# Moving the convolution's second half ahead of the sixth tile in a software-pipelined language-model tower

## The chip, the cores and the metric

The kernel runs on one core of one Trainium2 chip. The metric is the device time of the whole program in microseconds (us). Engines are named as in the profile: PE is the matrix engine (PEld its weight loads), ACT the scalar engine, DVE the vector engine, POOL the general-purpose engine, SP the engine that issues most transfers.

## The reference, cut to what matters

```python
def reference(x, wte, w1, b1, w2, b2, W, bias, A, Bf, coeffs, scales):
    # x: 16 sequences of 1024 token ids; vocabulary 1024, embedding 64
    h = tok(x, wte, w1, b1, w2, b2)
    h = h + attn(layernorm(h))
    h = h + ffn(layernorm(h), W, bias, A, Bf, coeffs, scales)
    return h

def tok(idx, wte, w1, b1, w2, b2):
    sh = shifted_indices(idx)              # the 16 last tokens at each position
    x = wte[sh] as (batch, t, 16 * 64)
    return tanh(x @ w1 + b1) @ w2 + b2     # (16, 1024, 1024)

def attn(x):                               # autocorrelation, the 6 best lags,
    ...                                    # softmax over them, rolled sums of x

def ffn(x, W, bias, A, Bf, coeffs, scales):
    out = einsum('bsd,od->bso', x, W) + bias
    upd = sum over 16 experts e of coeffs*scales * (x A_e^T) Bf_e^T
    return out + upd
```

The output is 16 x 1024 x 1024 float32, 67 MB. The sum over the 16 shifted embeddings times `w1` is a convolution over time. The kernel shows, by a certificate that it computes beside the work, that lag 0 takes the whole softmax for these inputs, so that the attention returns its own input; if the certificate failed, a general branch behind the main loop would compute every row (it isn't taken here).

## The kernel before, in words

One sequence of 1024 positions is one unit of work, and it passes through three stages: *front* (gather the embedding rows, transpose them, convolve, add `b1`, tanh), *mid* (transpose h, compute mean and variance of each position from moments, scale h), and *back* (the large product into 1024 output columns, in 8 tiles of 128 positions, evicted and stored). A step runs the front of sequence a, the mid of sequence a-1 and the back of sequence a-2 together. `steps` (L294) unrolls steps 0 to 3, runs steps 4 to 15 in a loop that holds two steps, and unrolls steps 16 and 17. All three stages are active in steps 2 to 15, which makes fourteen steps.

Each engine has its own program with an order written out by hand, and engines are tied by semaphores alone. The order within one full step is this.

PE (L1238 to L1271): tile 0 and its rank terms; `transpose_h`, `moments_of(0)`; `transpose_rows`; tile 1; `moments_of(1)`; tiles 2 and 3 with their rank terms; `conv_half(0)`; tile 4 (`even_tile(2)`), `four_rank_terms(2)`, tile 5 (`odd_tile(2)`); `conv_half(1)`; `transpose_scaled`; tile 6 (`even_tile(3)`), `four_rank_terms(3)`, tile 7 (`odd_tile(3)`). A tile is six products of 512 columns (L1092), that is three terms of a high/low split for each of two halves of the columns. The four rank terms are the "strips": four matmuls of 8 rows each (L1118), which close an even tile and open the odd tile that follows, in all four banks of `o_ps`. A half of the convolution is eight products of L1183 and four of L1189, all into the one bank `conv_ps`. `conv_half(hh)` waits until DVE has added the half before it out of that bank (`shifts_added`, L1180). An even tile with its number q waits until tile 2q-2 is evicted by ACT and by DVE (L1105, L1106; for the first tile of a step this is tile 6 of the step before), and the strips wait for tile 2q-1 (L1114, L1115).

ACT: `tile_out` (L511) evicts the first 512 columns of every tile. Around the change its order is: `keep_h_hi` three times (L547); `keep_odd(0)` (L534), which copies the convolution's odd half out of the bank; tile 4; `take_tanh(0)` (L539); tile 5; `keep_odd(1)`; two casts of `u_hi` behind the transposes (L603); the cast of `xT` (L605); `take_tanh(1)`; tile 6; tile 7.

DVE: `tile_out` (L711) evicts the other 512 columns. Around the change: two `keep_h_lo` (L866, L869); `add_shifts(0)` (L790), which adds the two parts of the convolution's half; tile 4; tile 5; `scale_h` (L812 to L823, six operations), which needs `beta` from POOL (L443) and on which `transpose_scaled` waits; `add_shifts(1)`; two subtractions into `u_lo` (L900); tile 6; tile 7.

POOL gathers the next sequence's rows with eight indirect transfers a step (L403) and computes the inverse standard deviations (L431 to L443). SP stores the output in four pairs of tiles per step (L360), each of 1 MB, when both engines have evicted the pair; pair 2 is tiles 4 and 5, pair 3 is tiles 6 and 7.

Of the kernel before, what the change touches and what calls it, by code (L numbers as in the profile page):

```python
# [67 lines left out]
def tower_kernel(nc, ids, wte, w1, b1, w2, b2, wT, bias, aT, bfT, coeffs, scales,  # L68
                 ident, dft, idft, acf, lags, out, force_general=False):
    ctx = ExitStack()  # L70
    with ctx:
# [218 lines left out]
        def in_step(k, g, u):  # L290

            return isinstance(g, int) and 2 * g + u == k
# [184 lines left out]
        def _(act):  # L477
# [26 lines left out]
            def tile_out(c, pc, i):  # L504

                q = i // 2
                if i % 2 == 0:

                    ge(act, stored[q], 16 * c)
                act.wait_ge(o_done, NT * c + i + 1)  # L510
                nc.scalar.activation(obuf[:, q, i % 2, 0:512], o_ps[:, 2 * (i % 2), :], ACT.Identity,  # L511
                                     bias=mean_sb[pc][:, i:i + 1], scale=a_sb[pc][:, i:i + 1]).then_inc(oa_kept, 1)

            def step(g, u, front, mid, back):
# [14 lines left out]
                def keep_odd(hh):  # L529

                    act.wait_ge(conv_done, 2 * a + hh + 1)
                    ge(act, shifts_added, 2 * a + hh)
                    n = HALF - hh
                    nc.scalar.copy(odd[0:E, HALF * hh + 1:HALF * hh + 1 + n], conv_ps[E:P, 0:n]).then_inc(odd_kept, 1)  # L534
# [7 lines left out]
                def keep_h_hi(n):  # L542

                    act.wait_ge(tanh_done, 2 * b + 2)
                    dst, src = ((u_hi[pb][0:E, 0:HALF], hT[pb][0:E, 0:HALF]), (hT[pb][E:P, HALF:T].bitcast(F32R), hT[pb][E:P, 0:HALF]),
                                (u_hi[pb][0:E, HALF:T], hT[pb][E:P, 0:HALF]))[n]
                    nc.scalar.copy(dst, src).then_inc(h_hi_kept, 1)  # L547
# [41 lines left out]
                    take_tanh(0)  # L589
                if mid and not front:  # L590
                    keep_h_hi(1)
                if back:
                    tile_out(c, u, 5)
                if mid and not front:
                    keep_h_hi(2)
                if back and not front and not mid:
                    tile_out(c, u, 6)
                if front and not in_step(1, g, u):
                    keep_odd(1)
                if mid:  # L600
                    act.wait_ge(ut_done, b + 1)
# [48 lines left out]
        def _(dve):  # L650
# [75 lines left out]
            def least_gap():  # L726


                dve.wait_ge(acf_done, 1)
                nc.vector.reduce_max(verdict[0:1, 1:2], conv_ps[0:1, :], AX.X).then_inc(acf_kept, 1)  # L730
                dve.wait_ge(acf_kept, 1)
                nc.vector.scalar_tensor_tensor(verdict[0:1, 2:3], mix_ps[0:1, 3 * P:3 * P + 1], 1.0 - 1.0 / 512, verdict[0:1, 1:2],
                                               ALU.mult, ALU.subtract).then_inc(acf_kept, 1)
# [19 lines left out]
            def give_verdict():  # L753

                dve.wait_ge(v_pool, 1)
                nc.vector.scalar_tensor_tensor(verdict[0:1, 5:6], verdict[0:1, 0:1], 4.0 * L, verdict[0:1, 4:5], ALU.mult,
                                               ALU.add).then_inc(v_dve, 1)
                dve.wait_ge(v_dve, 2)
                nc.vector.tensor_scalar(verdict[0:1, 6:7], verdict[0:1, 2:3], 0.98, -2 * GAP * EPS, ALU.mult,
                                        ALU.add).then_inc(v_dve, 1)  # L760
                dve.wait_ge(v_dve, 3)
                nc.vector.tensor_tensor(verdict[0:1, 7:8], verdict[0:1, 5:6], verdict[0:1, 6:7], ALU.is_le).then_inc(v_dve, 1)
                dve.wait_ge(v_dve, 4)
                scale, shift = (0.0, 1.0) if force_general else (-1.0, 1.0)
                nc.vector.tensor_scalar(flag[:, :], verdict[0:1, 7:8], scale, shift, ALU.mult, ALU.add).then_inc(flag_set, 1)

            def step(g, u, front, mid, back):
# [42 lines left out]
                def scale_h():  # L810

                    dve.wait_ge(scal_step, 7 * b + 7)  # L812
                    nc.vector.tensor_tensor(bh_row, h_row[:, :, 0:E],
                                            beta[:, :].unsqueeze(2).to_broadcast([P, NT, E]), ALU.mult).then_inc(u_ready, 1)
                    nc.vector.reciprocal(inv_a[:, :], a_sb[pb][:, :]).then_inc(x_step, 1)
                    nc.vector.tensor_copy(x_row[:, :, :, 2:4], both(beta).unsqueeze(3).to_broadcast([P, NT, 2, 2])).then_inc(x_step, 1)
                    dve.wait_ge(x_step, 3 * b + 1)
                    nc.vector.tensor_copy(x_row[:, :, :, 5:7], both(inv_a).unsqueeze(3).to_broadcast([P, NT, 2, 2])).then_inc(x_step, 1)
                    dve.wait_ge(x_step, 3 * b + 2)
                    nc.vector.tensor_tensor(x_row[:, :, :, 4], both(beta), x_row[:, :, :, 2].bitcast(F32), ALU.subtract)  # L820
                    dve.wait_ge(x_step, 3 * b + 3)
                    nc.vector.tensor_tensor(x_row[:, :, :, 7], both(inv_a), x_row[:, :, :, 5].bitcast(F32),
                                            ALU.subtract).then_inc(x_ready, 1)  # L823
# [38 lines left out]
                def keep_h_lo(hh):  # L862

                    dve.wait_ge(h_hi_kept, 3 * b + 1 + hh)
                    if hh == 0:
                        nc.vector.tensor_tensor(u_lo[pb][0:E, 0:HALF], hT[pb][0:E, 0:HALF], u_hi[pb][0:E, 0:HALF].bitcast(F32),  # L866
                                                ALU.subtract).then_inc(h_lo_kept, 1)
                    else:
                        nc.vector.tensor_tensor(u_lo[pb][0:E, HALF:T], hT[pb][E:P, 0:HALF], hT[pb][E:P, HALF:T],  # L869
                                                ALU.subtract).then_inc(h_lo_kept, 1)  # L870
# [11 lines left out]
                if not front and not mid:  # L882
                    least_gap()
                    give_verdict()
                if mid and not front:
                    keep_h_lo(0)
                if back:
                    tile_out(c, u, 5)
                if mid and not front:
                    keep_h_lo(1)  # L890
                if mid and not in_step(1, g, u):
                    scale_h()
                if back and not front and not mid:
                    tile_out(c, u, 6)
                if front and not in_step(1, g, u):
                    add_shifts(1)
                if mid:
                    for odd_tiles in range(2):
# [109 lines left out]
        def _(pe):  # L1008
# [73 lines left out]
            def step(g, u, front, mid, back):  # L1082
# [26 lines left out]
                def four_rank_terms(q):  # L1109

                    if q == 0 and in_step(2, g, u):
                        pe.wait_ge(rows_in, 48)

                    ge(pe, oa_kept, NT * c + 2 * q)  # L1114
                    ge(pe, ov_kept, NT * c + 2 * q)  # L1115
                    for k in range(4):
                        rows = slice(XW * k, XW * k + NX)
                        ins = mm(o_ps[:, k, :], xT[u][rows, P * q:P * (q + 1)], extra[rows, 512 * (k % 2):512 * (k % 2 + 1)],  # L1118
                                 start=(k >= 2), stop=(k < 2))
                        if k == 1:  # L1120
                            ins.then_inc(o_done, 1)

                def odd_tile(q):

                    main_products(2 * q + 1).then_inc(o_done, 1)
# [46 lines left out]
                def conv_half(hh):  # L1172

                    if in_step(0, g, u) and hh == 0:
                        pe.wait_ge(shift_set, 2)
                        pe.wait_ge(pads_set, 2)
                        pe.wait_ge(pad_conv_kept, 1)
                    if hh == 0:
                        pe.wait_ge(et_lo_kept, 2 * a + 2)
                    ge(pe, shifts_added, 2 * a + hh)  # L1180
                    col = PAD + HALF * hh
                    for m in range(J // 2):
                        mm(conv_ps[:, :], shift_hi[:, 2 * m:2 * m + 2, :], et_hl[u][:, col - 2 * m:col - 2 * m + HALF],  # L1183
                           start=(m == 0), stop=False)
                    if hh == 0:
                        pe.wait_ge(et_top_kept, a + 1)
                        pe.wait_ge(et_back_kept, a + 1)
                    for m in range(J // 4):
                        last = mm(conv_ps[:, :], shift_lo[:, 2 * m:2 * m + 2, :], et_hh[u][:, col - 2 * m:col - 2 * m + HALF],  # L1189
                                  start=False, stop=(m == J // 4 - 1))  # L1190
                    last.then_inc(conv_done, 1)
# [64 lines left out]
                if back:  # L1256
                    even_tile(2)
                    four_rank_terms(2)
                    odd_tile(2)
                if back and not front:  # L1260
                    even_tile(3)
                    four_rank_terms(3)
                if front:
                    conv_half(1)
                if mid:
                    transpose_scaled()
                if back and front:
# [130 lines left out]
```

## Time and profile before

| | |
|---|---|
| Time, median of 3 runs | 404.94 us (403.8 to 409.43) |
| The profiled execution's own time | 404.97 us |
| Its span, first to last instruction | 403.1 us |
| Mean granted PE clock over the span | 0.987 |
| PE busy | 382.9 us, 95% of the span |
| DVE, ACT, POOL busy | 276.5, 246.3, 214.2 us |
| DMA | 79.86 MB, of which 67.12 MB written to memory |

The profile is of one execution. A row of the timeline gives start and duration in us, engine, line, operation, output and inputs by the program's names; in square brackets stands the engine's idle time before it and what ended it. PE's ends are modelled, so the starts of matmuls are the better measure of its pace. The chain of waits follows the work that ended last back through the program and lists it in order of time.

### The profile page before, as it was taken

Reading aid. Unit: us, or ns where it says so; the run is one execution under the profiler, and the core shown is the slowest. Engines: PE = TensorE matmul, PEld = TensorE weight load, DVE = VectorE, ACT = ScalarE, POOL = GpSimd, SP = SyncE. Lnnn points to the kernel's source line nnn. Section 1 sums busy time; section 2 is a strip of 40 time slices with the busy share of each in tenths; the row PEclk is TensorE's granted clock in tenths of the full one; section 3 lists DMA queues with packets and bytes.
Section 4 is the critical chain, followed back from the end, with each engine's and each line's share of the span. In section 5 each row is a group of like instructions: output and inputs, shape, how many; then the busy total and the mean of one; then the engine's idle time right before and its main releaser. Section 6 shows DMA issues by size and latency. Waiting matters only on the chain.

```text
span 403.1 us, 6527 instructions
## 1 busy us (share of the span) xinstructions
PE 382.9 (95%) x1908; PEld 278.7 (69%) x1908; DVE 276.5 (69%) x602; ACT 246.3 (61%) x362; POOL 214.2 (53%) x283
## 2 busy tenths in 40 slices
PE   2999699999999999999999999999999999999992
PEld 1554377777777777777777777777777777777661
DVE  2745438686777778686858677777858686866751
ACT  2524267676766675776667676667677666764641
POOL 6774626657374737466574737473856654412200
PEclk9999879999999999999999999999999999999998
DMA  8783005455565555555545556554565554555575
GB/s 212 238 329 118 5 17 210 161 228 179 215 227 212 196 179 213 201 211 199 230 143 228 202 218 224 195 208 163 213 217 213 182 229 149 212 204 208 211 312 213
DMA packets 27684, 79.86 MB, mean 198 GB/s; under 512 B 6186, under 2 KB 7482, under 8 KB 27668
## 3 DMA queue, kind: packets, MB, share of 16 engines
q1 hardware_dynamic: 22960, 75.18, 48.4%
q0 software_dynamic: 4096, 4.20, 4.8%
q10 hardware_dynamic: 612, 0.27, 0.4%
q8 instruction: 8, 0.13, 0.1%
q14 instruction: 8, 0.07, 0.1%
HBM read 12.40 MB, written 67.12 MB: 197 GB/s over the span
## 4 chain that ended last, share of the span: by engine, by line
PE 85%; POOL 5%; issue 3%; DMA 2%; DVE 2%; ACT 0%; DVEq 0%; POOLq 0%
PE o_ps L1092 46%; PE conv_ps L1183 14%; PE o_ps L1118 7%; PE conv_ps L1189 7%; POOL gathered L403 4%; PE sum_ps L1157 2%; PE sum_ps L1131 2%; PE et_ps L1137 2%; PE mix_ps L1169 2%; PE sum_ps L1169 2%; PE et_ps L1147 2%; DMA gathered<-in_wte,idx_now 1%; DMA ids_sb<-in_ids 1%; DVE obuf L711 1%; PE conv_ps L1077 0%
## 5 line engine op out<-in xcount | busy, mean ns | idle before, releaser
L403 POOL DMA_INDIRECT gathered<-in_wte,idx_now x128 | 127.4, 996 | 44.2 <-issue 34.4
L511 ACT ACTIVATE obuf<-o_ps,mean_sb,a_sb 128x512 f32<-128x512 f32 x128 | 99.7, 779 | 74.8 <-PE o_ps L1118 46.5
L711 DVE TENSOR_SCALAR obuf<-o_ps,a_sb,mean_sb 128x512 f32<-128x512 f32 x128 | 102.4, 809 | 57.6 <-PE o_ps L1092 33.1
L1092 PE MATMUL o_ps<-w_hi,u_hi 128*128 128x512 f32 x256 | 110.2, 430 | 0.0
L1092 PE MATMUL o_ps<-w_lo,u_hi 128*128 128x512 f32 x256 | 101.2, 395 | 0.0
L1092 PE MATMUL o_ps<-w_hi,u_lo 128*128 128x512 f32 x256 | 101.2, 395 | 0.0
L1183 PE MATMUL conv_ps<-et_hl,shift_hi 128*128 128x512 f32 x256 | 67.0, 405 | 0.0
L1092 PEld LDWEIGHTS o_ps<-w_hi,u_hi 128*128 128x128 f32 x256 | 48.1, 188 | 21.2 <-issue 12.3
L1183 PEld LDWEIGHTS conv_ps<-et_hl,shift_hi 128*128 128x128 f32 x256 | 49.2, 193 | 12.8 <-issue 1.1
L431 POOL TENSOR_SCALAR var_eps<-var 128x8 f32<-128x8 f32 x16 | 3.1, 196 | 100.8 <-DVE var L840 93.4
L1092 PEld LDWEIGHTS o_ps<-w_lo,u_hi 128*128 128x128 f32 x256 | 48.1, 188 | 11.5
L1092 PEld LDWEIGHTS o_ps<-w_hi,u_lo 128*128 128x128 f32 x256 | 48.3, 189 | 6.8
L534 ACT COPY odd<-conv_ps 64x512 f32<-64x512 f32 (+1 forms) x32 | 18.7, 584 | 40.7 <-PE conv_ps L1189 40.7
L790 DVE TENSOR_TENSOR hT<-conv_ps,odd 64x512 f32<-64x512 f32 x32 | 21.9, 683 | 28.1 <-ACT odd L534 27.6
L1189 PE MATMUL conv_ps<-et_hh,shift_lo 128*128 128x512 f32 x128 | 35.1, 396 | 0.0
L1118 PE MATMUL o_ps<-extra,xT 8*128 8x512 f32 x256 | 32.3, 495 | 0.1
L433 POOL TENSOR_TENSOR inv_std<-var_eps,minus_half 128x8 f32<-128x8 f32 x16 | 27.4, 1713 | 2.3 <-POOL var_eps L431 1.8
L1118 PEld LDWEIGHTS o_ps<-extra,xT 8*128 8x128 f32 x256 | 12.3, 181 | 23.6 <-issue 23.6
L1189 PEld LDWEIGHTS conv_ps<-et_hh,shift_lo 128*128 128x128 f32 x128 | 24.4, 190 | 5.7
L443 POOL TENSOR_TENSOR beta<-var_eps,minus_half 128x8 f32<-128x8 f32 x16 | 27.0, 1685 | 2.3 <-POOL var_eps L441 1.8
L539 ACT ACTIVATE hT<-hT,b_col 64x512 f32<-64x512 f32 x32 | 22.9, 716 | 6.9 <-DVE hT L790 6.6
L900 DVE TENSOR_TENSOR u_lo<-sum_ps,u_hi 64x512 fp32r<-64x512 f32 x32 | 22.1, 689 | 3.1 <-ACT u_hi L603 2.2
(132 smaller groups left out, 444.0 us busy)
## 6 DMA issues: line engine op xcount, KB each, us to landing
out<-obuf SPq DMA_DIRECT2D x63, 1024.0 KB, 4.0
h_all<-in_wT SPq DMA_DIRECT2D x4, 1024.0 KB, 6.5
gathered<-in_wte,idx_now POOLq DMA_INDIRECT x128
aT_sb<-in_aT SPq DMA_DIRECT2D x1, 1024.0 KB, 10.5
bfT_sb<-in_bfT SPq DMA_DIRECT2D x1, 1024.0 KB
obuf<-in_w SPq DMA_DIRECT2D x2, 256.0 KB
lagged<-xbar_twice SPq DMA_DIRECT2D x1, 512.0 KB
out<-obuf SPq DMA_DIRECT2D x1, 512.0 KB, 4.2
```

Source lines behind the costliest of these rows:

```text
L403: pool.indirect_dma_start(gathered[p][:, i, :], None, wte, bass.IndirectOffsetOnAxis(ap=idx_now[p][:, i:i + 1].bitcast(U32), axis=0),).the ...
L433: pool.tensor_tensor(inv_std[:, :], var_eps[:, :], minus_half[:, :], ALU.pow).then_inc(scal_step, 1)
L443: pool.tensor_tensor(beta[:, :], var2_eps[:, :], minus_half[:, :], ALU.pow).then_inc(scal_step, 1)
L511: nc.scalar.activation(obuf[:, q, i % 2, 0:512], o_ps[:, 2 * (i % 2), :], ACT.Identity, bias=mean_sb[pc][:, i:i + 1], scale=a_sb[pc][:, i: ...
L539: nc.scalar.activation(hT[u][rows, 0:HALF], hT[u][rows, 0:HALF], ACT.Tanh, bias=b1_col[rows, 0:1]).then_inc(tanh_done, 1)
L711: nc.vector.tensor_scalar(obuf[:, q, i % 2, 512:L], o_ps[:, 2 * (i % 2) + 1, :], a_sb[pc][:, i:i + 1], mean_sb[pc][:, i:i + 1], ALU.mult, ...
L790: nc.vector.tensor_tensor(hT[u][E * hh:E * hh + E, 0:HALF], conv_ps[0:E, :], odd[0:E, cols], ALU.add).then_inc(shifts_added, 1)
L900: nc.vector.tensor_tensor(tiles_of(u_lo[pb][E:P, :], odd_tiles), pair_bank(sum_ps, odd_tiles), tiles_of(u_hi[pb][E:P, :], odd_tiles).bitca ...
L1092: last = mm(o_ps[:, 2 * (i % 2) + n, :], lhsT, rhs[:, 512 * n:512 * (n + 1)], start=(i % 2 == 0 and f == 0), stop=(i % 2 == 1 and f == len ...
L1118: ins = mm(o_ps[:, k, :], xT[u][rows, P * q:P * (q + 1)], extra[rows, 512 * (k % 2):512 * (k % 2 + 1)], start=(k >= 2), stop=(k < 2))
L1183: mm(conv_ps[:, :], shift_hi[:, 2 * m:2 * m + 2, :], et_hl[u][:, col - 2 * m:col - 2 * m + HALF], start=(m == 0), stop=False)
L1189: last = mm(conv_ps[:, :], shift_lo[:, 2 * m:2 * m + 2, :], et_hh[u][:, col - 2 * m:col - 2 * m + HALF], start=False, stop=(m == J // 4 - 1))
```

## The change

In the fourteen full steps `conv_half(1)` is issued directly behind `four_rank_terms(2)`, ahead of `odd_tile(2)` (tile 5). ACT takes `keep_odd(1)` ahead of its eviction of tile 5, and DVE takes `scale_h` and `add_shifts(1)` ahead of its eviction of tile 5. Steps 0, 1, 16 and 17 keep their order. Nothing is added or removed, and no wait is changed.

```diff
@@ ACT
                 if mid and not front:
                     keep_h_hi(1)
+                if front and back:
+                    keep_odd(1)
                 if back:
                     tile_out(c, u, 5)
                 if mid and not front:
                     keep_h_hi(2)
                 if back and not front and not mid:
                     tile_out(c, u, 6)
-                if front and not in_step(1, g, u):
+                if front and not mid:
                     keep_odd(1)
@@ DVE
+                if mid and front and back:
+                    scale_h()
+                if front and back:
+                    add_shifts(1)
                 if mid and not front:
                     keep_h_lo(0)
                 if back:
                     tile_out(c, u, 5)
                 if mid and not front:
                     keep_h_lo(1)
-                if mid and not in_step(1, g, u):
+                if mid and not front:
                     scale_h()
                 if back and not front and not mid:
                     tile_out(c, u, 6)
-                if front and not in_step(1, g, u):
+                if front and not mid:
                     add_shifts(1)
@@ PE
                 if back:
                     even_tile(2)
                     four_rank_terms(2)
+                if front:
+                    conv_half(1)
+                if back:
                     odd_tile(2)
                 if back and not front:
                     even_tile(3)
                     four_rank_terms(3)
-                if front:
-                    conv_half(1)
                 if mid:
                     transpose_scaled()
```

## Rows read from the trace of the kernel before

**Rows 1.** The page: busy us, share of the span and instructions of each engine.
```profile
PE 382.9 (95%) x1908; PEld 278.7 (69%) x1908; DVE 276.5 (69%) x602; ACT 246.3 (61%) x362; POOL 214.2 (53%) x283
```

**Rows 2.** The waits, longest in total first (us in total, times, longest).
```profile
PEld o_ps L1092 <- ACT obuf L511: 2.1, 12, 0.2
```

**Rows 3.** The chain that ended last, in order of time, one full step (start us, us, what).
```profile
199.01 1.40 PE o_ps L1092 x6
200.41 0.43 PE o_ps L1118
200.84 1.60 PE o_ps L1092 x6
...
205.22 0.44 PE sum_ps L1131 x4
...
207.92 3.00 PE o_ps L1092 x12
...
211.36 0.59 PE sum_ps L1157 x4
```

**Rows 4.** Timeline: the sum of the convolution's first half, and PE's load behind the strips.
```profile
199.95 0.68 DVE L790 TENSOR_TENSOR hT<-conv_ps,odd 64x512 f32<-64x512 f32 x1
200.77 0.19 PEld L1092 LDWEIGHTS o_ps<-w_hi,u_hi 128*128 128x128 f32 x1 [0.24 <-issue]
```

**Rows 5.** Timeline of step 0: a second half that did wait for that sum.
```profile
24.38 0.68 DVE L790 TENSOR_TENSOR hT<-conv_ps,odd 64x512 f32<-64x512 f32 x1 [1.08 <-ACT odd L534]
25.11 1.75 PEld L1183 LDWEIGHTS conv_ps<-et_hl,shift_hi 128*128 128x128 f32 x8 [0.56 <-DVE hT L790]
```

**Rows 6.** Timeline: PE and ACT from tile 5 to the next step's first tile.
```profile
202.27 2.00 PE L1183 MATMUL conv_ps<-et_hl,shift_hi 128*128 128x512 f32 x8
202.47 0.78 ACT L511 ACTIVATE obuf<-o_ps,mean_sb,a_sb 128x512 f32<-128x512 f32 x1 [0.20 <-PE o_ps L1092]
205.05 0.60 PE L1131 MATMUL sum_ps<-ident_sb,u_rows 128*128 128x128 f32 x4
205.25 0.58 ACT L534 COPY odd<-conv_ps 64x511 f32<-64x511 f32 x1 [2.00 <-PE conv_ps L1189]
205.86 1.18 ACT L603 CAST u_hi<-sum_ps 64x512 fp32r<-64x512 f32 x2
...
208.42 0.78 ACT L511 ACTIVATE obuf<-o_ps,mean_sb,a_sb 128x512 f32<-128x512 f32 x1
209.25 0.19 PEld L1092 LDWEIGHTS o_ps<-w_hi,u_hi 128*128 128x128 f32 x1 [0.18 <-ACT obuf L511]
209.35 0.40 PE L1092 MATMUL o_ps<-w_hi,u_hi 128*128 128x512 f32 x1
```

**Rows 7.** Timeline: an eviction on ACT with a cast directly behind it.
```profile
196.27 0.78 ACT L511 ACTIVATE obuf<-o_ps,mean_sb,a_sb 128x512 f32<-128x512 f32 x1 [0.82 <-PE o_ps L1092]
196.95 0.61 ACT L547 CAST u_hi<-hT 64x512 fp32r<-64x512 f32 x1
```

**Rows 8.** Timeline: `beta` on POOL, and what DVE does around `scale_h`.
```profile
198.43 1.69 POOL L443 TENSOR_TENSOR beta<-var_eps,minus_half 128x8 f32<-128x8 f32 x1 [0.18 <-POOL var_eps L441]
200.88 0.81 DVE L711 TENSOR_SCALAR obuf<-o_ps,a_sb,mean_sb 128x512 f32<-128x512 f32 x1 [0.26 <-PE o_ps L1118]
203.20 0.68 DVE L813 TENSOR_TENSOR u_rows<-u_rows,beta 128x512 f32<-128x512 f32 x1
204.25 0.19 DVE L822 TENSOR_TENSOR x_row<-inv_a,x_row 128x16 fp32r<-128x16 f32 x1
```

**Rows 9.** A stretch: length, then busy us of PE, PEld, DVE, ACT, POOL, then PEclk, DMA share, GB/s.
```profile
207.60:210.40 2.80, 2.80 (x15) 2.02 (x14) 2.01 (x3) 2.33 (x4) 1.87 (x2) 1.00 0.10 25
```

**Rows 10.** Timeline: the step's last gather, and its consumer on PE.
```profile
206.27 0.95 POOL L403 DMA_INDIRECT gathered<-in_wte,idx_now  x1 [0.30 <-issue]
212.13 0.47 PEld L1147 LDWEIGHTS et_ps<-ident_sb,gathered 128*128 128x128 f32 x4
```

**Rows 11.** Timeline: a later step's first operation of `scale_h`.
```profile
334.67 0.74 DVE L813 TENSOR_TENSOR u_rows<-u_rows,beta 128x512 f32<-128x512 f32 x1
```

## The prediction

> **What bounds the kernel now.** I read the busy times first. PE is busy for 382.9 of 403.1 us, 95% of the span, and DVE and ACT for 69% and 61% [rows 1]. So in the fourteen full steps the time is the length of PE's programme plus whatever stall it gets, and the other engines count only where one of them releases PE late. I then read the chain in order of time through one full step [rows 3]. It stays on PE throughout. Six products of 512 columns take 1.40 us, which is 0.233 us each, wherever they follow other full products; behind the strips they take 1.60 us. The twelve products at 207.92 take 3.00 us, and 3.00 is just 1.60 + 1.40: the first six stand behind strips (tile 7), the second six are tile 0 of the next step. So there is no stall of PE in this step that a better order could remove.
>
> The list of waits shows the one place in the full steps where another engine nearly stops PE: twelve times a load of L1092 waited for ACT's eviction, 2.1 us in total [rows 2], that is 0.175 each. The timeline shows where this is [rows 6]: the load for tile 0 of the next step, at 209.25, starts 0.05 us after ACT's eviction of tile 6 has ended (208.42 + 0.78 = 209.20). Its product follows at 209.35, and that is in time, since the twelve products around it run without a gap (3.00, above). A load could go as soon as the product before has started, 0.23 earlier than its own product, at 209.12; this one had only 0.10. So the wait costs nothing now, but I take its reserve as used up. Those twelve places are the spot on which this change is decided.
>
> **The change part by part.** On PE nothing is added or removed, only the order strips, tile 5, convolution, transposes becomes strips, convolution, tile 5, transposes. The surcharge of 1.60 - 1.40 = 0.20 us behind the strips moves from tile 5 to the convolution. The chain shows such a surcharge also where something quite different follows the strips: four transposes take 0.59 behind strips and 0.44 behind the convolution, 0.15 more [rows 3]. So I take the sum of PE's work as unchanged, 0; the bounds are a gain of 0.05 (0.20 - 0.15) and, if the convolution behind strips cost nothing extra at all, a gain of 0.20 a step.
>
> *The wait of the second half for the first.* The convolution's second half may start only when DVE has added the first half out of the bank. The slot it now takes is that of tile 5, whose first load goes at 200.77; the sum in that step ends at 199.95 + 0.68 = 200.63 [rows 4]. How long PE takes to notice is shown in step 0, where a second half did wait: the sum ended at 24.38 + 0.68 = 25.06 and the load went at 25.11, 0.05 later [rows 5]. So the release is at 200.68 for a load at 200.77, and 0.09 us are to spare. In this step the sum's end and the load are 0.14 apart, and the engines' pattern repeats from step to step. The cost is 0; it is hidden by tile 4 and the strips (1.40 + 0.43 us), and without that cover each 0.1 us of lateness is 0.1 us of PE, in each of fourteen steps.
>
> *`scale_h` ahead of tile 5.* It needs `beta`, which POOL ends at 198.43 + 1.69 = 200.12. In the new order DVE gets to it when tile 4 is evicted, at 200.88 + 0.81 = 201.69, so `beta` is 1.6 us early. `scale_h` takes 204.25 + 0.19 - 203.20 = 1.24 us and would end near 202.9 instead of 204.4 [rows 8], while the transposes that wait for it come at 205.05 [rows 6]. The cost is 0. No one behind it on DVE is held: the convolution's second half now ends 1.4 us before the transposes, near 203.85, `keep_odd(1)` takes 0.58 and `add_shifts(1)` 0.68, so DVE is free for tile 5, ready at 205.25, with little over 0.1 us to spare. `take_tanh(1)`, which needs that sum, gets it earlier than now.
>
> *ACT's tail.* This is the part that costs. Let T be the first transpose. Now ACT begins `keep_odd(1)` at T + 0.20 (205.25 against 205.05), the release by the last convolution product, and from there it runs back to back through two casts, `xT`, the tanh and tile 6 [rows 6] (what is left out between 207.04 and 208.42 is the cast of `xT` and the tanh). In the new order the last thing ahead of the transposes is tile 5, so ACT begins the eviction of tile 5 at T + 0.20 (today it stands just so against the convolution that follows: 202.47 against 202.27). The instruction at the head of the tail is thus an eviction and no longer a copy, and the casts are queued behind it. By the full durations that is 0.78 - 0.58 = 0.20 us more. But ACT starts the next one before the last has ended: behind an eviction a cast starts after 196.95 - 196.27 = 0.68 us [rows 7], behind the copy after 205.86 - 205.25 = 0.61 [rows 6]. I take the starts, as they measure the engine's pace: the whole tail comes 0.07 us later, with 0.20 as the upper bound and 0 as the lower, should PE have some reserve left. Tile 6 then ends at 209.27 in this step's times, the load of tile 0 goes at 209.32, and since nothing is left to absorb it, tile 0 is 0.07 us late. It happens at the twelve places where the load already waits for ACT [rows 2]; behind step 15 tile 0 isn't first. That is 12 x 0.07 = 0.84 us, bounds 0 and 12 x 0.20 = 2.4 us.
>
> The Trainium skill, "TensorE: Matmul & The Clock Gate", section "Architectural detail: the array is 16× 32×32, not 1× 128×128", says that ACT and DVE take their queues strictly in order, while PE can pull loads of weights ahead of running products. The trace agrees with the first half as far as ACT's tail shows it [rows 6]; by the second half a late load could be absorbed and the cost would be 0, but the load at 209.25 did wait for its release, and I keep the 0.84.
>
> *DVE's tail* begins with tile 5 at T + 0.20 where `add_shifts(1)` stood at T + 0.82, so it is no later than now; it waits for ACT's first cast at T + 1.5, as now.
>
> *The stores.* Pair 2 is complete some 2.8 us later, near 206.1 instead of 203.3, and SP issues it then. Its traffic of about 4 us now falls into the stretch from 207.6 to 210.4, where the transfers use 0.10 of the engines' time [rows 9]; pair 3 follows at about 210.4. SP's queue has nothing else. The gathers on POOL's queue are the other thing that this touches: the last one of the step is issued by 207.2 and PE needs it at 212.13 [rows 10], so it has 4.9 us to land. The cost is 0.
>
> The sum: the profiled execution took 404.97 us, its span of 403.1 and 1.9 around it. 404.97 + 0.84 = 405.8 us. The median of the runs shown, 404.94, is the same within 0.03, so this stands for the median too.
>
> **The rivals.** *A: the second half waits for the first.* For it speaks the small reserve of 0.09 us, and that DVE comes to the sum by a long row of operations with hardly a pause. An operation of DVE is at times slower: the first one of `scale_h` took 0.74 in a later step, 0.06 above the 0.68 here [rows 8, 11]. Five such operations in the row would be 0.30, less 0.09 leaves 0.2 us a step: 14 x 0.2 = 2.9, so 408.7 us. Against it speaks that the list of waits has no line that grew out of such a spread, and that the change touches nothing ahead of the sum. It decides from 0.09 us of lateness on.
>
> *B: the store of pair 2 holds up the gathers.* It would have to make the last gather land later than 4.9 us behind its issue. If it were served only when the store is through (206.1 + 4.1 for the store, and as much again as a gather's own 0.95), it would be there near 211.2, still 0.9 early. Were it 1.0 us late after all, the price is 14 us, 419.8 us. The Trainium skill, "DMA: Bandwidth & Descriptors", section "Queues, rings and completion order", has each transfer engine take turns between its queues packet by packet; by that rule the gather gets its share beside the store and B doesn't occur. No row here shows a landing time of a gather.
>
> *C, on the other side: the convolution is cheaper behind the strips than tile 5.* The mechanism is the 0.20 us that PE loses at the strips' end. If it comes from the strips and the next product both writing `o_ps`, the convolution, which writes another bank, would escape it. That gives 14 x 0.20 = 2.8 us, so 405.8 - 2.8 = 403.0 us. It decides as soon as more than 0.06 us a step is saved, which outweighs the 0.84. Against it speak the transposes, which write another bank too and pay 0.15 [rows 3].
>
> *D: nothing happens.* ACT's 0.07 us is absorbed by PE and the time stays at 405.0 us. For it speaks that the starts of loads are read to 0.01 us and I can't see the real reserve of the product behind.
>
> **How the numbers follow.** The forecast has 0.58, D 0.18, A 0.12, C 0.09, B 0.03. The range should leave out no more than 0.2: it takes in the forecast with its bounds (405.0 to 407.4), D, A to its price of 408.7 and most of C, and I add some tenths for the spread of medians: 403.3 to 409.0 us. Two per cent, about what a measurement of this kernel tells from no change, is 8.1 us. Only B and a far stronger A pass it above (over 413.0), 0.03; nothing that I can price passes it below (under 396.8), 0.01; so 0.96 for no difference.
>
> **What the profile of the changed kernel would show.** If I'm right, PE's full step is 0.07 us longer than now and its load of tile 0 waits for ACT a little longer at the same places, near 0.25 us each; ACT runs from tile 5 through tile 6 without a pause; the first load of the second half shows no wait for L790; and the convolution's first products behind the strips carry the 0.2. For A there would be a row of waits of PE's load of L1183 for DVE's L790, fourteen times; for B a wait of the transposes L1147 for the gather; for C a full step that is shorter than now. I would be wrong in the main if the step came out shorter, or longer by over 0.2 us.

## The result and the profile after

| | before | after |
|---|---|---|
| Median of 8 runs each | 403.62 us | 407.09 us |
| Lowest and highest | 402.29, 409.43 | 404.90, 408.32 |
| Ratio after to before, 95% interval | | 1.0077 (1.0045 to 1.0108) |
| The profiled execution, its span | 404.97, 403.1 us | 408.32, 406.5 us |

The change made the kernel 0.8% slower, some 3.1 us by the ratio (403.62 x 0.0077), with 1.8 to 4.4 us by the interval. The highest time before, 409.43, is of a run in the kernel's slower state, and the ratio leaves it out. The forecast was 405.8 us, 0.84 over the 404.97 of the profiled execution.

Here is where the time went. The first view is the chain that ended last, in order of time, over one full step of the changed kernel (start us, us, what); L1098, L1124, L1189, L1195, L1137 and L1163 are the L1092, L1118, L1183, L1189, L1131 and L1157 of before.

```profile
202.34 0.43 PE o_ps L1124 x2
202.76 2.07 PE conv_ps L1189 x8
204.83 0.93 PE conv_ps L1195 x4
205.76 1.40 PE o_ps L1098 x6
207.16 0.44 PE sum_ps L1137 x4
...
209.43 0.44 PE o_ps L1124 x3
209.87 3.20 PE o_ps L1098 x12
213.07 0.43 PE o_ps L1124 x2
213.50 0.59 PE sum_ps L1163 x4
...
231.98 3.20 PE o_ps L1098 x12
```

Tile 5 behind the convolution now takes 1.40 where it took 1.60 behind the strips [rows 3], and the convolution's eight products take 2.07 where they take about 1.85 elsewhere, as the surcharge has moved to them. So these two cancel. The one piece that grew with nothing to set against it is the twelve products of tile 7 and tile 0, which take 3.20 against 3.00 [rows 3]. From 209.87 to 231.98 is a step, 22.11 us. The same piece of the kernel before recurs after 21.91 us:

```profile
229.83 3.01 PE o_ps L1092 x12
```

So a full step lost 0.20 us in one place; over eleven steps in a row the mean is 0.21 (22.12 from 99.24 to 342.56, against 21.91 from 98.37 to 339.38 before). The timeline of the changed kernel shows the releaser; these are ACT and PE's loads around that place.

```profile
205.80 0.58 ACT L534 COPY odd<-conv_ps 64x511 f32<-64x511 f32 x1 [1.60 <-PE conv_ps L1195]
207.20 0.78 ACT L511 ACTIVATE obuf<-o_ps,mean_sb,a_sb 128x512 f32<-128x512 f32 x1 [0.81 <-PE o_ps L1098]
208.00 1.19 ACT L605 CAST u_hi<-sum_ps 64x512 fp32r<-64x512 f32 x2
209.21 0.59 ACT L607 CAST xT<-et_ps 128x512 fp32r<-128x512 f32 x1
209.82 0.72 ACT L539 ACTIVATE hT<-hT,b_col 64x512 f32<-64x512 f32 x1
210.57 0.78 ACT L511 ACTIVATE obuf<-o_ps,mean_sb,a_sb 128x512 f32<-128x512 f32 x1
...
202.70 1.70 PEld L1189 LDWEIGHTS conv_ps<-et_hl,shift_hi 128*128 128x128 f32 x8 [0.24 <-DVE hT L792]
...
211.40 0.19 PEld L1098 LDWEIGHTS o_ps<-w_hi,u_hi 128*128 128x128 f32 x1 [0.38 <-ACT obuf L511]
```

ACT runs back to back from tile 5 (207.20) through tile 6 (210.57 + 0.78 = 211.35), and the load of tile 0 goes 0.05 later, at 211.40. Its idle time is 0.38 where it was 0.18 [rows 6]. DVE's eviction of tile 6, for which the load waits as well, was over earlier, at 210.06 + 0.81 = 210.87. Reckoned from the first transpose (207.00, against 205.05 before), the load comes at + 4.40 instead of + 4.20. The cause of the 0.20 is at the head of the tail: the first cast starts 0.80 us behind tile 5's start, not 0.68 as I had taken, where it started 0.61 behind the copy before. The list of waits sums it up:

```profile
PEld o_ps L1098 <- ACT obuf L511: 4.5, 12, 0.4
PEld conv_ps L1189 <- DVE hT L792: 4.0, 15, 0.6
```

The first line grew from 2.1 us [rows 2] by 2.4, twelve times 0.20. The second is new, and is a good example of a wait that costs nothing: behind strips every load sits idle for 0.24 us anyway [rows 4], so the line names a releaser (the sum ended at 201.86 + 0.68 = 202.54, the load went at 202.70, not 0.05 but 0.16 later) and 14 x 0.24 us make up most of it, but the load sits idle no longer than tile 5's load did in that slot. The list has no line in which PE waits for the gathers.

The profiled executions differ by 3.4 us in span. From the start of the transposes of step 2 (57.80 before, 58.40 after) to the end of tile 7 of step 15 (362.88 and 366.29) it is 305.1 against 307.9 us, 2.8 more; 0.6 us was already lost ahead of the first changed instruction, where the two programs are the same.

### The profile page after: what moved, and what is told of

Same layout as the page of the kernel before. It is cut to its first block, busy times and chain, and to the rows that moved or that the text cites. A ratio compares the mean times of both kernels' runs of the same rounds, so it can differ in the third digit from the quotient of the medians.

```text
span 406.5 us, 6527 instructions
## 1 busy us (share of the span) xinstructions
PE 384.4 (95%) x1908; PEld 278.2 (68%) x1908; DVE 276.0 (68%) x602; ACT 246.4 (61%) x362; POOL 212.7 (52%) x283
## 4 chain that ended last, share of the span: by engine, by line
PE 91%; DMA 4%; DVE 2%; SPq 1%; ACT 1%; issue 0%; DVEq 0%; ACTq 0%
PE o_ps L1098 45%; PE conv_ps L1189 15%; PE conv_ps L1195 7%; PE o_ps L1124 7%; DMA aT_sb<-in_aT 4%; PE o_ps L1030 3%; PE sum_ps L1163 2%; PE sum_ps L1137 2%; PE et_ps L1143 2%; PE sum_ps L1175 2%; PE mix_ps L1175 2%; PE et_ps L1153 2%; PE sum_ps L1036 1%; PE o_ps L1074 1%; DVE obuf L713 1%; PE conv_ps L1083 0%
## 5 line engine op out<-in xcount | busy, mean ns | idle before, releaser
L511 ACT ACTIVATE obuf<-o_ps,mean_sb,a_sb 128x512 f32<-128x512 f32 x128 | 99.7, 779 | 83.4 <-PE o_ps L1124 49.1
L403 POOL DMA_INDIRECT gathered<-in_wte,idx_now x128 | 125.9, 984 | 45.4 <-issue 35.6
L1098 PE MATMUL o_ps<-w_hi,u_hi 128*128 128x512 f32 x256 | 109.9, 429 | 0.1
L1098 PE MATMUL o_ps<-w_lo,u_hi 128*128 128x512 f32 x256 | 101.3, 396 | 0.0
L1098 PE MATMUL o_ps<-w_hi,u_lo 128*128 128x512 f32 x256 | 101.2, 395 | 0.0
L1189 PE MATMUL conv_ps<-et_hl,shift_hi 128*128 128x512 f32 x256 | 67.8, 407 | 0.0
L1098 PEld LDWEIGHTS o_ps<-w_hi,u_hi 128*128 128x128 f32 x256 | 48.1, 188 | 21.0 <-issue 9.1
L1189 PEld LDWEIGHTS conv_ps<-et_hl,shift_hi 128*128 128x128 f32 x256 | 47.7, 191 | 14.9 <-DVE hT L792 4.0
L1098 PEld LDWEIGHTS o_ps<-w_lo,u_hi 128*128 128x128 f32 x256 | 48.1, 188 | 11.6
L1098 PEld LDWEIGHTS o_ps<-w_hi,u_lo 128*128 128x128 f32 x256 | 48.3, 189 | 7.6
L1195 PE MATMUL conv_ps<-et_hh,shift_lo 128*128 128x512 f32 x128 | 35.0, 395 | 0.0
L1124 PE MATMUL o_ps<-extra,xT 8*128 8x512 f32 x256 | 32.3, 495 | 0.2 <-DVE obuf L713 0.2
L1124 PEld LDWEIGHTS o_ps<-extra,xT 8*128 8x128 f32 x256 | 12.3, 181 | 23.6 <-issue 23.6
L1195 PEld LDWEIGHTS conv_ps<-et_hh,shift_lo 128*128 128x128 f32 x128 | 24.1, 189 | 5.6
## 6 DMA issues: line engine op xcount, KB each, us to landing
bfT_sb<-in_bfT SPq DMA_DIRECT2D x1, 1024.0 KB, 12.4
```

What stands on the lines that cost most here:

```text
L403: pool.indirect_dma_start(gathered[p][:, i, :], None, wte, bass.IndirectOffsetOnAxis(ap=idx_now[p][:, i:i + 1].bitcast(U32), axis=0),).the ...
L1098: last = mm(o_ps[:, 2 * (i % 2) + n, :], lhsT, rhs[:, 512 * n:512 * (n + 1)], start=(i % 2 == 0 and f == 0), stop=(i % 2 == 1 and f == len ...
```

## The experiments

**Take the load off ACT's tail, in the kernel after and in the one before.** In both, the tanh of the second half goes behind tile 6.

```diff
-                if front:
+                if front and not back:
                     take_tanh(1)
                 if back and (front or mid):
                     tile_out(c, u, 6)
+                if front and back:
+                    take_tanh(1)
                 if back:
                     tile_out(c, u, 7)
```

On the changed kernel:

> The changed kernel, with ACT's tanh of the second half (0.72 us) taken behind its eviction of tile 6 instead of ahead of it, in the fourteen full steps. Theory 'ACT's tail sets PE back': tile 6 is out 0.75 us earlier, the load of tile 0 finds it done, the line PEld o_ps <- ACT obuf goes from 4.5 us to 0 and the twelve products take 3.00 again instead of 3.20; the full step is 21.91 us as before the change and the time is that of the kernel before (403.6, ratio 1.000). Rival 'the new order on PE or the late store of pair 2 costs by itself': the step stays at 22.1 and the ratio at 1.008.

Measured: 403.83 us (12 runs), ratio to the kernel before 0.9994 (0.997 to 1.0019). The chain over the same twelve products, and the one after it:

```profile
206.70 3.00 PE o_ps L1100 x12
...
228.63 2.99 PE o_ps L1100 x12
```

The step is 21.93 us, the stall is gone, and so is the line of PE's loads that waited for ACT's L511; the list of waits goes down to 0.2 us. The stretch over the fourteen full steps, from step 2's transposes (56.68) to the first twelve products in a row of step 16 (365.42), takes 308.7 us, against 308.5 in the kernel before (57.80 to 366.27) and 311.3 in the changed one (58.40 to 369.68). PE keeps the new order and SP the late store here, so within 0.3 us both are free of charge: the loss was ACT's tail. On the kernel before:

> The kernel before with the same move of the tanh. Theory 'the twelve waits of before were covered': the line PEld o_ps <- ACT obuf (2.1 us) goes away, the full step stays 21.91 us, ratio 1.000. Rival 'they did cost something': up to 12 x 0.13 = 1.6 us less, ratio 0.996.

Measured: 403.79 us (12 runs), ratio 0.9997 (0.998 to 1.0013), step 21.90 us (from 205.55 to 227.45, by the chain).

```profile
205.55 3.00 PE o_ps L1094 x12
```

The twelve waits of 0.18 us had been covered, as the unbroken 3.00 had said. Only at a thirteenth place, the first in time, between steps 2 and 3, did the kernel before lose something: there the twelve products took 3.17 and with the tanh moved they take 2.99. The list of waits had put that place down to "issue", not to ACT; the change made it 0.22 worse as well (the two tiles and the gap take 3.39), so the loss of the change is at thirteen places and not at twelve.

**PE alone.** The order of PE is the changed one; ACT and DVE keep the order of the kernel before.

```diff
                 if back:
                     even_tile(2)
                     four_rank_terms(2)
+                if front:
+                    conv_half(1)
+                if back:
                     odd_tile(2)
...
-                if front:
-                    conv_half(1)
```

> Only PE's order is changed; ACT and DVE keep the order of before. DVE then comes to scale_h behind tile 5 only, which is released 0.2 us behind the first transpose's old place; 0.73 + 0.68 us later its first result is there, so the transposes start some 1.6 us late in each of 14 steps: + 23 us, 427 us, with a line of waits of PE for DVE's L813. If the transposes weren't bound to scale_h so tightly, only ACT's tail would be longer by keep_odd: 0.6 to 0.8 us a step, 412 to 415 us.

Measured: 430.45 us in one run, against 403.44 for the kernel before. Here are DVE's part of one step, by the timeline, and a line from the list of waits:

```profile
215.37 0.81 DVE L711 TENSOR_SCALAR obuf<-o_ps,a_sb,mean_sb 128x512 f32<-128x512 f32 x1 [3.58 <-PE o_ps L1092]
216.10 0.68 DVE L813 TENSOR_TENSOR u_rows<-u_rows,beta 128x512 f32<-128x512 f32 x1
```

```profile
PEld sum_ps L1131 <- DVE u_rows L813: 30.9, 15, 3.8
```

DVE stood idle for 3.58 us ahead of tile 5 while `scale_h` waited behind it, and the first transpose could go at 216.84, when 216.10 + 0.68 was over. The step became 23.86 us (by the chain, 219.96 to 243.82), 1.95 more than before; I had worked out 1.6 for the first transpose and left out that the transposes behind it then wait for the rest of `scale_h` one by one. So the full change costs 3.1 us and not 27 because ACT and DVE were reordered with PE. The run takes back all three of their moves at once; that it is `scale_h` that matters is read from the trace, where the transposes wait for L813, and the moves were not tried one by one.

**The reserve of ACT's tail, measured by making it longer in the kernel before.**

```diff
                     act.wait_ge(xt_done, b + 1)
+                    if front and back:
+                        nc.scalar.copy(spare[:, :], et_ps[:, :])
                     nc.scalar.copy(xT[pb][:, :], et_ps[:, :]).then_inc(xt_kept, 1)
```

> The kernel before with one more copy on ACT (0.61 us from start to start, its result isn't used) between the two casts behind the transposes and the cast of xT, in the fourteen full steps. Theory 'the load of tile 0 follows ACT's tile 6 one for one, with no reserve left': tile 0 is 0.61 us late at 13 places, 7.9 us, 411.5 us, ratio 1.020, and the wait of PEld for ACT's eviction is 0.18 + 0.61 = 0.79 each. If a reserve r were left, 13 x (0.61 - r): with r = 0.13, 6.2 us, ratio 1.015.

Measured: 409.85 us, ratio 1.0140 (1.0106 to 1.0174). That looks like the second case, a reserve of 0.13, but the timeline says otherwise:

```profile
209.37 0.59 ACT L607 CAST spare<-et_ps 128x512 fp32r<-128x512 f32 x1
209.85 0.59 ACT L608 CAST xT<-et_ps 128x512 fp32r<-128x512 f32 x1
210.47 0.72 ACT L540 ACTIVATE hT<-hT,b_col 64x512 f32<-64x512 f32 x1
211.22 1.45 ACT L512 ACTIVATE obuf<-o_ps,mean_sb,a_sb 128x512 f32<-128x512 f32 x2
...
212.05 0.19 PEld L1095 LDWEIGHTS o_ps<-w_hi,u_hi 128*128 128x128 f32 x1 [0.67 <-ACT obuf L512]
```

The extra copy takes only 0.48 us from start to start (209.37 to 209.85), not 0.61, since the next one starts ahead of its end. The load's idle time went from 0.18 to 0.67, by 0.49, and the step from 21.91 to 22.42 us (ACT's tile 5 recurs from 204.78 to 227.20). So PE follows one for one within 0.03 us and no reserve was left. 13 x 0.5 = 6.5 us is what the trace has over the stretch of fourteen steps (314.9 against 308.5), and it agrees with the measured 5.7 (403.86 x 0.014) within its interval of 4.3 to 7.0. What was wrong was my price of the copy.

**Why the cast starts 0.80 behind the eviction and not 0.68.** The first idea was that a cast which moves rows 0 to 63 to rows 64 to 127 can't start early. In the changed kernel, the two casts are swapped (with the semaphore's counts on DVE), so that the one which stays on rows 64 to 127 comes first:

```diff
-                    for odd_tiles in range(2):
+                    for odd_tiles in (1, 0):
                         nc.scalar.copy(tiles_of(u_hi[pb][E:P, :], odd_tiles), ...
```

> The changed kernel with the two casts behind the transposes in the other order, on ACT and on DVE: first the one that stays on rows 64 to 127, then the one that moves rows 0 to 63 to 64 to 127. Theory 'the cast that crosses rows can't start under the tail of the eviction' (0.80 us from start to start behind tile 5, where 0.68 was seen behind other evictions): the interval becomes 0.68, the stall falls from 0.20 to 0.08 us a step and the ratio from 1.008 to 1.004. Rival 'it is the place and not the rows' (for instance the wait on PE's semaphore ahead of the cast): interval 0.80 and ratio 1.008 as now.

Measured: 406.52 us (10 runs), ratio 1.0069 (1.0044 to 1.0094), and on ACT:

```profile
207.27 0.78 ACT L511 ACTIVATE obuf<-o_ps,mean_sb,a_sb 128x512 f32<-128x512 f32 x1 [0.81 <-PE o_ps L1098]
208.07 1.18 ACT L605 CAST u_hi<-sum_ps 64x512 fp32r<-64x512 f32 x2
```

The distance from start to start is 0.80 still, so crossing isn't it, and this idea fell. I then lined up the evictions of the full steps that have work right behind them: 0.68 behind tiles 0, 3 and 4, where the next operation begins at row 0, and 0.80 behind tiles 1 and 5 and, in the first experiment, behind tile 6 with the tanh of the second half. In these the next operation reads or writes from row 64. The next run puts such an operation behind tile 3, in the kernel before:

```diff
+                    keep_h_hi(1)
                     keep_h_hi(0)
-                    keep_h_hi(1)
                     keep_h_hi(2)
@@ DVE
-                    dve.wait_ge(h_hi_kept, 3 * b + 1 + hh)
+                    dve.wait_ge(h_hi_kept, 3 * b + (2 if front else 1 + hh))
```

> The kernel before with the order of the first two casts behind tile 3 swapped on ACT, so that the one that reads and writes rows 64 to 127 stands directly behind the eviction. So far ACT started the next operation 0.68 us behind an eviction's start where that operation begins at row 0 (tiles 0, 3 and 4), and 0.80 where it reads or writes from row 64 (tiles 1 and 5, either order of the casts, and tile 6 with the tanh of rows 64 to 127). Theory 'it is the rows': 0.80 behind tile 3 here. Rival 'it is the place or the wait ahead of the operation': 0.68 as before. The time stays that of before.

Measured: 404.38 us in one run (403.86 for the kernel before), and

```profile
195.72 0.78 ACT L511 ACTIVATE obuf<-o_ps,mean_sb,a_sb 128x512 f32<-128x512 f32 x1 [0.82 <-PE o_ps L1092]
196.53 0.62 ACT L547 CAST hT<-hT 64x512 fp32r<-64x512 f32 x1
```

0.81 where it was 0.68 [rows 7]: same line, same place, same wait, other rows. It is so in all fourteen full steps (0.80 to 0.81, against 0.67 to 0.68 before). The output is another buffer too, but that isn't it: in step 16 of the kernel before, a cast into `u_hi` that reads from row 64 stands behind tile 5 (374.56 and 375.36), again 0.80. So the rows decide for what follows an eviction. That an operation begins at row 0 isn't enough elsewhere: in the kernel before tile 6 begins at row 0 behind the tanh of rows 64 to 127, at 208.42 [rows 6], 0.74 after that 0.72 us operation's start at 207.68. It may be the change of the first row that counts; no run here separates the two readings.

**The reserve of the second half.** One more subtraction goes ahead of the sum of the first half, in the changed kernel and in the one before.

```diff
                     else:
+                        if front and back:
+                            nc.vector.tensor_tensor(spare[:, :], hT[pb][E:P, 0:HALF], hT[pb][E:P, HALF:T],
+                                                    ALU.subtract)
                         nc.vector.tensor_tensor(u_lo[pb][0:E, HALF:T], ...
```

> The changed kernel with one more subtraction on DVE (0.71 us from start to start, its result isn't used) ahead of the sum of the convolution's first half, in the fourteen full steps. The changed kernel's trace has that sum done at 202.54 and the second half's first load at 202.70, with 0.04 for the hand-over, so a reserve of some 0.12 us. Theory 'the second half now hangs on that sum with 0.1 us in hand': PE's load of the second half waits about 0.6 us in each full step, 14 x 0.6 = 8.3 us more than the changed kernel, about 415 us, ratio 1.029. Rival 'DVE's place has slack of its own': as the changed kernel, 407, 1.008.

> The same extra subtraction in the kernel before. There tile 5 lies between the sum and the second half (1.40 us), so the sum can come 0.7 later for nothing: the step stays 21.91 us and the ratio 1.000. If DVE's later evictions of tiles 4 and 5 or scale_h came late for PE instead, up to 0.5 us a step, 7 us, ratio 1.017.

Measured on the changed kernel: 416.19 us, ratio 1.0306 (1.0274 to 1.0337). On the kernel before: 404.76 us (10 runs), ratio 1.0022 (0.9999 to 1.0044). The traces, first the changed kernel's with the later sum:

```profile
203.74 0.68 DVE L793 TENSOR_TENSOR hT<-conv_ps,odd 64x512 f32<-64x512 f32 x1
...
204.48 1.68 PEld L1193 LDWEIGHTS conv_ps<-et_hl,shift_hi 128*128 128x128 f32 x8 [0.75 <-DVE hT L793]
```

The load's idle time is 0.75 where 0.24 would be there anyway, so the stall is 0.51 us in a step, and the step is 22.64 us (211.64 to 234.28 by the chain) against 22.11. The subtraction delays the sum by 0.61 only, for DVE too starts the next one early; less 0.51 leaves 0.10 us of reserve, which is what the prediction had as 0.09. Not every step has this stall: in steps 2, 3, 14 and 15 the load's idle time is 1.14 and the stall 0.90, since there the subtraction behind the added one (L875) took 1.10 us instead of 0.68. By the steps the total is 13 x 0.21 + 10 x 0.51 + 4 x 0.90 = 11.4 us over the kernel before, and the trace has 11.5 over the stretch of fourteen steps (320.0 against 308.5). The ratio says 12.4 (11.1 to 13.6). The spans differ by 9.5 only (412.6 against 403.1), because this execution came to step 2's transposes 2.0 us earlier (55.82 against 57.80). Why that subtraction is slower in four steps isn't known; it is so in the kernel before with the same addition too, and without the addition it takes 0.69 in every full step. In the kernel before the same delay left the twelve products at 3.00 and the step at 21.92 us (207.22 to 229.14): tile 5 between the sum and the second half hid all of it, the four slow subtractions too (the stretch takes 308.6 against 308.5). The change costs nothing here in itself, but it gives up 1.4 us of cover.

## Why the prediction was right, and where it was mis-sized

The direction, the mechanism and the place were right, and the time lies in the range. The step "ACT's tail" was mis-sized: I put 12 x 0.07 = 0.84 us, and it is 13 x 0.21 = 2.7 us, which lies inside the interval of the comparison (1.8 to 4.4) and above the bound of 2.4 that I had set for this term. The load's wait came out at 0.38, not near 0.25, and the step grew by 0.20 to 0.21, just where I had put the sign of being wrong in the main (over 0.2).

That 405.8 came as near to 407.09 as it did is partly luck. The base of the forecast, 404.97 for the profiled execution and 404.94 for the median of three runs, was some 1.3 us above the median of eight, 403.62, and this hid half of what the term lacked.

- *0.07 or 0.20.* The prediction had both prices, by starts and by full durations, and chose the starts. The reasoning (starts measure the engine's pace) was sound, but the row it used, a cast behind tile 3 on rows 0 to 63, isn't the same case as the cast behind tile 5, which writes from row 64. A nearer row was in the same trace: tile 1 is followed by a cast that writes from row 64, at 0.80. Less the 0.61 behind the copy that is 0.19, so the upper bound of 0.20 was the truth for each place. These are the two rows, tile 1 and the cast behind it, on ACT in the kernel before:

```profile
214.29 0.78 ACT L511 ACTIVATE obuf<-o_ps,mean_sb,a_sb 128x512 f32<-128x512 f32 x1 [0.22 <-PE o_ps L1092]
215.09 1.05 ACT L527 CAST et_hh<-et_hl 64x1024 fp32r<-64x1024 f32 x1
```

- *Twelve or thirteen.* I counted the places by the waits that name ACT. The thirteenth stood in the list as "issue"; counting the places by the program would have given it.
- *No reserve left at tile 0.* Right: PE follows ACT one for one, in the changed kernel, with the longer tail, and back again with the tanh moved.
- *A, the second half waits for the first.* It didn't happen; the reserve of 0.09 was real, 0.10 by the run with the later sum. That run also shows what the rival feared: where one subtraction of DVE took 0.42 longer, the stall grew by 0.39; in the changed kernel itself it took 0.69 in every full step. My own sign for it, a row of waits of L1183 for L790, came up all the same, without a cost: the sign should have been an idle time above 0.24.
- *B, the gathers.* No wait for them after step 1. *C, a cheaper convolution behind strips.* It didn't occur: the surcharge went from tile 5 (1.60 to 1.40) to the convolution (1.85 to 2.07), which writes another bank. *D* fell with the stall.
- *`scale_h` at no cost.* Right, and by the trace of PE alone it is what keeps the change from costing 27 us.
- *DVE's tail and the stores.* Right: with ACT's tail relieved, the changed kernel has the step of before within 0.03 us. DVE was free for tile 5 with the forecast 0.1 us to spare (the sum ended at 206.42 + 0.68 = 207.10, tile 5 came at 207.20).

What isn't settled: the ratio gives 3.1 us, the medians differ by 3.5, and the steps explain 2.7. The start-up ahead of the first changed instruction varies between the profiled executions by more than the rest (step 2's transposes come at 55.60 to 58.40), and I have put nothing down to it.

## What to carry to other kernels

Where an engine that looks idle by its busy share (ACT, 61%) runs back to back just ahead of the place where it releases the bound engine, its queue there can be part of the critical path with no reserve, as it was here: price every exchange in that tail by the operation that comes to stand at its head and the one behind it. A line in the list of waits is a cost only where the idle time exceeds what the same place shows without it; conversely a wait that is only just covered is a warning. The remedy is to look in that tail for work that nobody needs yet (here a tanh that could go behind the eviction) before the reordering is undone. Here that gave the time of the kernel before back, and nothing beyond it.

## What the runs showed of the hardware that was not expected

Behind an eviction of 0.78 us ACT started the next operation after 0.68 us where that one begins at row 0, and after 0.80 where it reads or writes from row 64; the same L547 did both, depending on its rows. Two copies of all 128 rows overlapped as well (0.59 long, 0.48 apart). The Trainium skill, "ScalarE: Activation LUTs", section "What ACT_TABLE_LOAD costs", says that activations issued one behind the other overlap by about 93 ns; the trace agrees for the operations that begin at row 0 behind an eviction (0.78 - 0.68 = 0.10), and for the others the measurement shows no overlap. Why the rows matter was not tried.
